# Attention: value products in two banks and reordered, identity products in TensorE's waits, and the preparation's row passes on GpSimd

### What does this kernel compute?

```python
def _L0_xattn_ref(x, ctx, dist, ...):
    for i in range(4):
        q = einsum('bfd,dnh->bfnh', _norm(x), Wq[i]) * 64 ** -0.5
        k = einsum('btd,dnh->btnh', ctx, Wk[i])
        v = einsum('btd,dnh->btnh', ctx, Wv[i])
        bias = relu(dist[..., None] @ Wth[i] + bth[i]) @ Wto[i] + bto[i]
        w = softmax(einsum('btnh,bfnh->bnft', k, q) + mask + bias)
        x = x + einsum('bnft,btnh->bfnh', w, v) @ Wo[i]
        x = x + relu(_norm(x) @ Wf1[i] + bf1[i]) @ Wf2[i] + bf2[i]
    return _norm(x)
x = x + _L0_xattn_ref(_layernorm(x), ctx_1024, ...)
q, k, v = (einsum('bsd,hdk->bhsk', _layernorm(x), W) + b ...)       # 16 heads of 8
weights = softmax(where(causal, -1e9, q @ k.T / sqrt(8)))
x = x + (weights @ v) @ Wo + bo
x = x + experts(_layernorm(x))       # eight, the best two of each row weighted
```

### What was edited?

It does four things. In the prologue, the four row passes over `x_all` and the one that writes `x_n` are issued by GpSimd and no longer by VectorE. In the self attention, the turned weights go through two banks instead of three, the mix, its turned form and its projection use the other two in turn, `mix(b)` waits for the addition of batch b-2 instead of b-1, and `project(b-1)` comes after `mix(b)`. VectorE's order follows: `scaled(b+1)` comes ahead of `added(b)`. And `keep_warm(n)` issues n products of the identity with itself, whose output nobody reads: 12 after `early_products`, 8 in slot 20 of the last step, 8 after the logits of batch 0 and 3 after those of batch 1.

```diff
@@ -505,6 +505,11 @@
                     pe.matmul(ps_m[:, 0:128], hid_t[:, c * 128:(c + 1) * 128], wf2[:, c, :], start=c == 0, stop=False)
                 pe.matmul(ps_m[:, 0:128], ones[0:1, :], bf2[0:1, :], start=False, stop=True).then_inc(small, 1)
 
+        def keep_warm(n):
+
+            for _ in range(n):
+                pe.matmul(ps_g[:, 0:128], ident[:, :], ident[:, :], start=True, stop=True)
+
         def early_products(s):
 
             pe.wait_ge(early_rows, 1)
@@ -529,6 +534,9 @@
                 mix(kind, s, 2 * j)
                 if kind == LAST and j == 17:
                     early_products(s)
+                    keep_warm(12)
+                if kind == LAST and j == 20:
+                    keep_warm(8)
                 if kind != LAST and j < QUARTERS:
                     add_quarter(s, j)
                 if j < NH - 1:
@@ -866,7 +874,7 @@
         mask_used = sem("mask_used")
         upper_ctx, lower_ctx = sem("upper_ctx"), sem("lower_ctx")
         upper_turned_ctx, lower_turned_ctx = sem("upper_turned_ctx"), sem("lower_turned_ctx")
-        uppers = sem("uppers")
+        uppers, rows_out, x_n_ready = sem("uppers"), sem("rows_out"), sem("x_n_ready")
 
         fills = []
         for i in range(L):
@@ -994,6 +1002,10 @@
 
             pool.wait_ge(rows, 1)
             pool.tensor_tensor(rdev[:, :], dev[:, :], half[:, 1:2].to_broadcast([128, B]), ALU.pow).then_inc(powed, 1)
+            pool.wait_ge(powed, 1)
+            for b in range(B):
+                pool.tensor_scalar(x_all[:, b, :], x_all[:, b, :], moments[:, b, 0:1], rdev[:, b:b + 1],
+                                   ALU.subtract, ALU.mult).then_inc(rows_out, 1)
             add_bto(0)
             split_natural(0)
             pool.wait_ge(rows, 2)
@@ -1002,6 +1014,9 @@
             split_natural(1)
             split_turned(1)
             add_bto(1)
+            pool.wait_ge(rows, 3)
+            pool.tensor_scalar(x_n[:, :], x_all[:, 0, :], moments[:, 0, 0:1], rdev[:, 0:1],
+                               ALU.subtract, ALU.mult).then_inc(x_n_ready, 1)
             split_natural(2)
             split_turned(2)
             split_natural(3)
@@ -1025,7 +1040,7 @@
                         mm = pe.matmul(bank[:, k * 128:(k + 1) * 128], raw[rows_, i % 2, 2 * w, pair, :],
                                        raw[rows_, i % 2, 2 * w + 1, pair, :], start=True, stop=True)
                 elif what == "turn_x":
-                    pe.wait_ge(rows, 3)
+                    pe.wait_ge(x_n_ready, 1)
                     mm = pe.transpose(bank[:, 0:128], x_n[:, :], ident[:, :])
                 else:
                     if c == 0:
@@ -1125,19 +1140,14 @@
                     dve.wait_ge(mask_used, 1)
                 if k == 1:
 
-                    dve.wait_ge(powed, 1)
-                    for b in range(B):
-                        own(dve.tensor_scalar(x_all[:, b, :], x_all[:, b, :], moments[:, b, 0:1], rdev[:, b:b + 1],
-                                              ALU.subtract, ALU.mult))
+                    dve.wait_ge(rows_out, B)
                     own(dve.bn_stats(stats[:, 0, :], x_all[:, 0, :]))
                     dve.bn_aggr(moments[:, 0, :], stats[:, 0, :]).then_inc(rows, 1)
                 if k == 6:
                     dve.wait_ge(powed, 2)
                     dve.wait_ge(rows, 2)
                     own(dve.tensor_scalar(dev[:, 0:1], dev[:, 0:1], NORM_EPS, None, ALU.add))
-                    own(dve.reciprocal(rdev[:, 0:1], dev[:, 0:1]))
-                    dve.tensor_scalar(x_n[:, :], x_all[:, 0, :], moments[:, 0, 0:1], rdev[:, 0:1],
-                                      ALU.subtract, ALU.mult).then_inc(rows, 1)
+                    dve.reciprocal(rdev[:, 0:1], dev[:, 0:1]).then_inc(rows, 1)
                 while nf < len(mine[1]) and due(mine[1][nf], k):
                     empty(dve, mine[1][nf], True)
                     nf += 1
@@ -1254,34 +1264,41 @@
 
             n = 4 * b + q
             pe.wait_ge(s_exp, n + 1)
-            if n >= 3:
-                turned_out(pe, n - 3)
+            if n >= 2:
+                turned_out(pe, n - 2)
             for c in range(4):
-                mm = pe.transpose(ps_b[:, n % 3, c * 128:(c + 1) * 128], att[:, b % 2, 4 * q + c, :], ident[:, :])
+                mm = pe.transpose(ps_b[:, n % 2, c * 128:(c + 1) * 128], att[:, b % 2, 4 * q + c, :], ident[:, :])
             mm.then_inc(t_ready, 1)
 
         def mix(b):
 
             for q in (2, 3):
                 turned_out(pe, 4 * b + q)
-            if b >= 1:
-                pe.wait_ge(o_out, b)
+            if b >= 2:
+                pe.wait_ge(o_out, b - 1)
             pe.wait_ge(v_placed, b + 1)
             for h in range(SH):
-                mm = pe.matmul(ps_b[:, 3, 0:V_WIN], att_t[:, b % 2, h, :], v_wide[:, h * V_WIN:(h + 1) * V_WIN],
+                mm = pe.matmul(ps_b[:, 2 + b % 2, 0:V_WIN], att_t[:, b % 2, h, :], v_wide[:, h * V_WIN:(h + 1) * V_WIN],
                                start=h == 0, stop=h == SH - 1)
             mm.then_inc(m_ready, 1)
 
         def turn_mixed(b):
             pe.wait_ge(m_scaled, b + 1)
-            pe.transpose(ps_b[:, 3, 256:384], mixed[:, :], ident[:, :]).then_inc(m_turned, 1)
+            pe.transpose(ps_b[:, 2 + b % 2, 256:384], mixed[:, :], ident[:, :]).then_inc(m_turned, 1)
 
         def project(b):
             pe.wait_ge(m_out, b + 1)
-            pe.matmul(ps_b[:, 3, 384:512], mixed_t[:, :], w_o, start=True, stop=True).then_inc(o_ready, 1)
+            pe.matmul(ps_b[:, 2 + b % 2, 384:512], mixed_t[:, :], w_o, start=True, stop=True).then_inc(o_ready, 1)
+
+        def keep_warm(n):
+
+            for _ in range(n):
+                pe.matmul(ps_b[:, 0, 0:128], ident[:, :], ident[:, :], start=True, stop=True)
 
         logits(0)
+        keep_warm(8)
         logits(1)
+        keep_warm(3)
         pe.wait_ge(row_last, 1)
         for b in range(2, B):
             mm = pe.transpose(ps_b[:, 3, (b - 2) * 128:(b - 1) * 128], xn[:, b, :], ident[:, :])
@@ -1301,6 +1318,8 @@
         logits(2)
         for b in range(B):
             mix(b)
+            if b:
+                project(b - 1)
             if b + 1 < B:
                 turn(b + 1, 0)
                 turn(b + 1, 1)
@@ -1310,7 +1329,7 @@
             if b + 1 < B:
                 turn(b + 1, 2)
                 turn(b + 1, 3)
-            project(b)
+        project(B - 1)
 
         def turn_rows(b, bank):
             pe.wait_ge(rows_n, b + 1)
@@ -1374,13 +1393,18 @@
 
     @block.scalar
     def _(act):
+        def copy_mixed(b):
+
+            act.wait_ge(m_turned, b + 1)
+            act.activation(mixed_t[:, :], ps_b[:, 2 + b % 2, 256:384], ACT.Copy).then_inc(m_out, 1)
+
         def evacuate(n):
 
             b, q = n // 4, n % 4
             if b >= 2:
                 act.wait_ge(m_ready, b - 1)
             act.wait_ge(t_ready, n + 1)
-            act.activation(att_t[:, b % 2, 4 * q:4 * q + 4, :].rearrange("p h f -> p (h f)"), ps_b[:, n % 3, :],
+            act.activation(att_t[:, b % 2, 4 * q:4 * q + 4, :].rearrange("p h f -> p (h f)"), ps_b[:, n % 2, :],
                            ACT.Copy).then_inc(t_out_a, 1)
 
         for n in range(4 * B):
@@ -1405,13 +1429,10 @@
             if n >= 2 and (n - 2) % 4 != 3:
                 evacuate(n - 2)
             if n >= 8 and n % 4 == 0:
-                b2_ = n // 4 - 2
-                act.wait_ge(m_turned, b2_ + 1)
-                act.activation(mixed_t[:, :], ps_b[:, 3, 256:384], ACT.Copy).then_inc(m_out, 1)
+                copy_mixed(n // 4 - 2)
         evacuate(4 * B - 2)
         for b in (B - 2, B - 1):
-            act.wait_ge(m_turned, b + 1)
-            act.activation(mixed_t[:, :], ps_b[:, 3, 256:384], ACT.Copy).then_inc(m_out, 1)
+            copy_mixed(b)
         act.wait_ge(x_t2, 1)
         act.activation(xn_t[:, ALL], ps_a[:, 0, ALL], ACT.Copy).then_inc(x_t2_out_a, 1)
         act.wait_ge(gshift, 1)
@@ -1480,14 +1501,14 @@
             dve.wait_ge(t_ready, n + 1)
             if b >= 2:
                 dve.wait_ge(m_ready, b - 1)
-            dve.tensor_copy(att_t[:, b % 2, 12:16, :].rearrange("p h f -> p (h f)"), ps_b[:, n % 3, :]).then_inc(t_out_v, 1)
+            dve.tensor_copy(att_t[:, b % 2, 12:16, :].rearrange("p h f -> p (h f)"), ps_b[:, n % 2, :]).then_inc(t_out_v, 1)
 
         def scaled(b):
 
             dve.wait_ge(m_ready, b + 1)
             if b >= 1:
                 dve.wait_ge(m_turned, b)
-            src = ps_b[:, 3, 0:V_WIN].rearrange("p (h w) -> p h w", w=SK + 1)
+            src = ps_b[:, 2 + b % 2, 0:V_WIN].rearrange("p (h w) -> p h w", w=SK + 1)
             own(dve.reciprocal(rtotal[:, :], src[:, :, SK]))
             dve.tensor_tensor(mixed[:, :].rearrange("p (h k) -> p h k", k=SK), src[:, :, 0:SK],
                               rtotal[:, :].unsqueeze(2).to_broadcast([128, SH, SK]), ALU.mult).then_inc(m_scaled, 1)
@@ -1495,7 +1516,7 @@
         def added(b):
 
```

(8 more changed lines are left out.)

### What did one profiled run look like?

One profiled execution on the slowest core, in us unless ns is written; L12 is line 12 of the kernel. 1 busy time (PEld: TensorE's weight loads), 2 busy tenths in 40 slices (PEclk: granted clock), 3 DMA queues, 4 the chain that ended last, 5 costly groups with the idle time before them and its releaser, 6 DMA issues. The chain is left out here.

```text
span 2116.6 us, 33591 instructions
## 1 busy us (share of the span) xinstructions
PE 1907.1 (90%) x11978; PEld 1252.1 (59%) x11978; DVE 1890.1 (89%) x2869; ACT 1753.7 (83%) x1658; POOL 1782.1 (84%) x1039
## 2 busy tenths in 40 slices
PE   3679899998999899999999899989999899988779
PEld 3636566565656565655656565656666565665566
DVE  8989999999999899999999999999999999965431
ACT  5989899998989799988989898989999899843343
POOL 6379889998999899998989899998999899999100
PEclk9989999999999999999999999999999999999689
DMA  8759998989999999989999999999898989898300
GB/s 313 293 116 192 175 175 168 181 163 184 176 199 172 158 184 173 183 174 181 172 196 174 188 172 172 177 189 181 170 205 159 175 170 173 152 176 153 104 1 6
DMA packets 1080030, 361.27 MB, mean 171 GB/s; under 512 B 1066540, under 2 KB 1069112, under 8 KB 1070008
## 3 DMA queue, kind: packets, MB, share of 16 engines
q1 hardware_dynamic: 1079720, 358.06, 84.6%
q10 hardware_dynamic: 144, 1.05, 0.2%
HBM read 79.86 MB, written 10.75 MB: 43 GB/s over the span
## 5 line engine op out<-in xcount | busy, mean ns | idle before, releaser
L558 ACT ACTIVATE unit<-side,gw_all 128x2048 f32<-128x2048 f32 x480 | 1003.4, 2091 | 150.8 <-DVE ps_g L672 146.9
L319 POOL TENSOR_TENSOR part<-probs,part 128x1024 f16<-128x1024 f32 x512 | 1105.5, 2181 | 21.2 <-DMA probs_t<-part 2.0
L672 DVE SCALAR_TENSOR_TENSOR ps_g<-unit,gw_all,ps_g 128x1536 f32<-128x1536 f32 x450 | 937.1, 2082 | 0.2 <-issue 0.2
L440 PE MATMUL ps_u<-probs_t,ctx_h 128*128 128x256 f16 x6144 | 759.0, 274 | 44.2 <-DMA probs_t<-part 43.2
L417 PE MATMUL ps_s<-ctx_t,q_t 128*128 128x512 f16 x2976 | 730.6, 382 | 70.0 <-DVE tops L749 67.4
L440 PEld LDWEIGHTS ps_u<-probs_t,ctx_h 128*128 128x128 f16 x6144 | 598.4, 98 | 236.6 <-issue 77.2
L749 DVE CUSTOM_DVE_ANT_0 probs<-ps_s,bias 128x1024 f32<-128x1024 f32 x496 | 605.7, 1221 | 23.5 <-issue 21.8
L310 POOL CAST part<-probs 128x2048 f16<-128x2048 f32 x256 | 484.2, 1891 | 102.7 <-ACT probs L628 94.9
L417 PEld LDWEIGHTS ps_s<-ctx_t,q_t 128*128 128x128 f16 x2976 | 272.9, 98 | 479.6 <-DVE tops L749 180.7
L628 ACT ACTIVATE probs<-probs,negmax 128x2048 f32<-128x2048 f32 x256 | 510.6, 1995 | 47.8 <-DVE negmax L782 47.8
L453 PE MATMUL ps_g<-unit,diag 128*128 128x512 f32 x450 | 231.7, 597 | 6.7 <-DVE ps_g L672 6.7
(11 more groups left out here) (202 smaller groups left out, 1209.0 us busy)
## 6 DMA issues: line engine op xcount, KB each, us to landing
mask<-in_mask_Bx1x1xS_ff SPq DMA_DIRECT2D x16, 1024.0 KB, 6.5
side<-in_fside_BxSxS SPq DMA_DIRECT2D x15, 1024.0 KB, 7.4
ctx_h<-ctx_parts SPq DMA_DIRECT2D x15, 1024.0 KB, 6.2
ctx_in_rows<-in_ctx_both SPq DMA_DIRECT2D x8, 1024.0 KB, 11.5
raw<-in_head_weights SPq DMA_DIRECT2D x4, 2048.0 KB, 16.4
probs_t<-part SPq DMA_TRANSPOSE x512, 4.5
ctx_parts<-ctx_h SPq DMA_DIRECT2D x4, 1024.0 KB, 13.5
w<-in_ffn_w SPq DMA_DIRECT2D x2, 2048.0 KB
```

What stands on the lines that cost most here:

```text
L319: pool.tensor_tensor(part[:, j % 2, 1, lo:hi], probs[:, j % 2, lo:hi], part[:, j % 2, 0, lo:hi], ALU.subtract).then_inc(done, 1)
L440: mm = pe.matmul(out, ctx_h[:, of % 2, c_part, k, :], probs_t[:, pair % 2, p_part, k, :, :].rearrange("p h f -> p (h f)"), start=k == 0 an ...
L558: act.activation(unit[:, m % 2, :], side[:, lo:lo + T], ACT.Relu, scale=gw(to, k), bias=gw(to, K + k)).then_inc(unit_ready, 1)
L672: dve.scalar_tensor_tensor(out=bias[:, 1 - par, :] if m == K - 1 else ps_g[:, 0:hi], in0=unit[:, m % 2, 0:hi], scalar=gw(s + 1, 2 * K + m) ...
```

### How fast was the old version?

| what | value |
|---|---|
| median of 3 runs | 2117.34 us (2113.53 to 2123.63) |
| profiled execution, its own time | 2118.36 us |
| its span in the trace | 2116.6 us |
| busy share: TensorE, VectorE, ScalarE, GpSimd | 90%, 89%, 83%, 84% |
| granted TensorE clock over 1940:1960 / 1960:1970 / 1980:2000 us | 1.00 / 0.70 / 0.50 |
| the same over 2000:2003 / 2011.6:2016.6 / 2048.5:2055 us | 0.50 / 1.00 / 1.00 |

### What did the forecast say?

It took the prologue, where VectorE's sum of 32 units ends last, and the last 150 us, a chain through all engines, to matter: 8.5 + 4.5 + 2.5 + 5 + 1 + 4 - 2.5 = 23 us off 2117, 2094 us, range 2086 to 2104.

### Faster or slower?

New time over old: 0.9909, so faster.

The changed kernel takes 2097.51 us (median of 5 runs, 2093.55 to 2105.36) against 2117.34 us before (5 runs, 2113.53 to 2123.63). The ratio is 0.9909, 95% interval 0.989 to 0.9928: faster by 15 to 23 us, 19.8 us between the medians. The profiled execution took 2099.31 us, with a span of 2097.5 us.

What follows compares the result with a forecast made beforehand.

Steps and rivals of the forecast that it cites:

- Preparation: Prologue: VectorE's five row passes stand still for GpSimd; moved there they leave VectorE's chain, 9 us less, 8.5 counted for loads.
- Last step: Last step: identity products fill two TensorE waits, so twelve products, feed-forward and small products run at full clock: about 4.5 us.
- From there to the value products of batch 0: From the feed-forward to the first mix: clock was 0.50, VectorE and ScalarE bound most of it; 2.5 us gain.
- The wait for the addition of batch 0: Self attention: mix of batch 1 no longer waits 3.98 us for that addition; with the turn behind it about 5 us.
- The other two such waits: Self attention: the other two waits of a mix for an addition, about 0.6 us each; 1 us in the sum.
- The clock of the value products: Self attention mixes: 4 us or less each at full clock, 5.5 us together, half perhaps withheld; 4 us in the sum.
- What comes back: Self attention and end: fewer turning banks cost about 0.5 us a batch, later additions 1 us; 2.5 us back.
- way to no gain: Fillers at half clock outlast waits, delaying the chain some 4 us; loads bind prologue, later additions use up reordering: 2119 us.

### Why was the prediction right, and where its terms were off?

The forecast was 2094 us, within 2086 to 2104; measured were 2097.51 us, and 2117.34 before. The main cause of the outcome is that three stretches of the chain that sets the end became shorter by about the same amount. The largest share is the self attention: TensorE no longer waits 3.98 us for VectorE's addition of batch 0, and the value products of batch 1 behind that wait run at full clock. The sizes, from one trace of each kernel:

- The preparation's row passes no longer stand still behind GpSimd. With this part of the change alone the main part began 6.3 us earlier, and the kernel took 2108.81 us against 2114.65 for the kernel before in the same series.
- With the reordering and the two banks for the value products as well, but without the identity products, the stretch from the first value products to the end took 103.4 us instead of 110.3, 6.9 us less; the turning through two banks cost 0.55 us ahead of it. This kernel took 2102.33 us.
- The identity products shorten the stretch from the first turned rows of the last step to the first value products from 48.9 to 43.7 us, 5.2 us less (4.5 us in the trace of the changed kernel with one load moved).

The whole times of the last two kernels, 2102.33 and 2097.51 us, do not separate by themselves: their ratios to the kernel before, 0.9933 and 0.9909, have intervals that overlap.

**Preparation: 8.5 us forecast, 6.3 measured.** The forecast was that VectorE's five small row passes wait behind GpSimd and leave its chain when moved. This was right. In the kernel before, the first of four passes took 4.09 us and a fifth 4.16, each beside a GpSimd pass of 4.06 or 4.07 us; such a pass takes 0.35 us alone. With GpSimd held back until they were done the four took 1.49 us on the same engine, instead of 5.24. The Trainium skill, page "SBUF — State Buffer", section "SBUF: two separate sides", says that GpSimd and VectorE share a pair of ports as an exclusive lock, which VectorE needs for a pass that uses both of its port pairs or reads two inputs from SBUF, and that whichever engine starts first keeps it for its whole instruction. The traces agree, with a pass that began 0.58 us behind GpSimd's and took 3.57 us, and one, written with two inputs in SBUF, that began 0.30 us ahead of GpSimd's and took 0.36. What was off is the allowance for loads: VectorE came free 9.4 us earlier, but the last head weights were used only 6.1 us earlier (TensorE's products on them began at 74.13 us instead of 80.26), and VectorE's waits behind them grew from 1.4 to 4.9 us. With a 1 MB load moved behind those weights, 2.5 of the missing 3.1 us came back.

**Last step: 4.5 us forecast, 3.3 measured.** The forecast was that identity products in two waits keep TensorE's clock up to the end of the step. They kept the twelve products behind the first wait at 1.47 us (2.72 before) and the first feed-forward matrix at 1.13 us (2.05). The step that failed is that the clock would last: from 1970 us into the execution it was 0.50 all the same, after the feed-forward's short waits (1.08, 0.46 and 1.32 us), and the second matrix took 2.05 us as before. The Trainium skill, page "TensorE: Matmul & The Clock Gate", section "What's actually happening", says that the throttled clock is the default and activity releases it; the products behind filled waits agree, and the one that fell shows that filling two waits does not cover those that follow.

**From there to the value products of batch 0: 2.5 us forecast, 1.5 measured, of which 0.5 went back to the turning through two banks.** The first 8.0 us of this stretch are VectorE's chain up to the first exponential and did not change; and the logits of batch 2 stood at half clock again (2.09 us).

**The wait for the addition of batch 0: 5 us forecast, 4.5 measured.** From the value products of batch 0 to those of batch 1 it is 5.3 us less, of which 0.8 us is the shorter own time of the first. The 3.98 us wait fell to 0.83, which is for the copy of the turned weights.

**The other two such waits: 1 us forecast, 1.0 measured, by luck.** The forecast was that each wait of 0.59 us goes. In that place TensorE now waits 0.93 and 0.83 us, the first of them for the copy of the turned weights. What went is a wait of 1.63 us before the projection of batch 1, all of it between batches 1 and 2; between batches 2 and 3 nothing was gained.

**The clock of the value products: 4 us forecast, 3.0 measured,** 2.3 us at batch 1 and 0.8 at batch 0, less 0.2 at batch 2. The products of batch 1 took 6.46 to 6.56 us in the four traces in which the long wait stands before them, and 4.16 to 4.19 us in the three in which it does not, one of them without any identity product. The clock of the others is not settled by the change. Batch 0 took 4.30 us in the changed kernel and 5.66 in the same kernel with one load moved. Batches 2 and 3 took 5.69 and 5.65 us at a mean clock of 0.73, and 4.19 and 4.16 with that load moved; in the old order they took 5.54 and 5.61 us in one kernel and 7.19 and 4.16 in another with the same code there. Why the clock rises in one execution and not in the other is open.

**What comes back: 2.5 us forecast, 2.9 measured.** The forecast counted 0.5 us a batch for the fewer turning banks and 1 us at the end, which for four batches would be 3 us. Measured were 0.5 us in the turns before batch 0 (in the other batches it cannot be told from the stretches above) and 2.4 us from the last value products to the end. Of these, 0.75 us is the later addition (3.53 us instead of 2.78 from the end of the value products to the experts' first product), and most of the rest is the clock, which the forecast did not count here: those products took 3.56 us instead of 2.20, and 2.20 in the changed kernel without identity products.

The terms were too high by 6.4 us in sum: 23 us forecast, 16.6 found in the traces, whose spans differ by 19.1 us. The other 2.5 us lie in the main part, which the change does not touch and whose length varied by 11.0 us between profiled executions. Part of the closeness of 2097.5 to 2094 is thus luck.

The forecast's way to no gain, identity products that run at half clock and outlast their waits, did not come about in the last step (2.94 us in a wait of 3.75 and 1.95 in one of 2.86). Behind the first logits they did run at half clock (3.78 us) and outlast TensorE's wait of 3.43 us there. The logits of batch 1 began 0.2 us later for them, but were done at 1980.9 us, before VectorE took them at 1981.9.

### What carries over to other kernels?

A small pass whose duration in the trace equals that of a GpSimd pass beside it (here 4.16 us beside 4.07, for work of 0.35) is a wait, not work: move it, or start it ahead of that pass, and count as gain only what the next limit leaves (here a load, and 6.3 us of 9.4). When a wait of several microseconds goes, look at the products behind it: here their clock rose with it, and that was worth 2.3 us beside a wait of 4. Identity products that fill a wait helped here only up to the next short waits on TensorE's chain, so judge them by the products that follow, one by one.

### What did the runs show that was not expected?

VectorE's one-input pass is not the only form that stands still: with two inputs in SBUF one pass of 128x128 took 3.95 us beside GpSimd's two-input pass, the next three 0.35 us. The bias passes, which read one input from SBUF and one from PSUM, did not: two of them took 4.80 us beside such a GpSimd pass, and 4.80 to 4.82 us elsewhere. GpSimd itself needs 0.78 us for one of the row passes, 0.35 us on VectorE. And with the same order on TensorE, the value products of batches 2 and 3 ran at a clock of 0.73 in the changed kernel and of 1.00 in that kernel with one load moved, 1.5 us apart for each batch.
